# Decoder layer: routed tokens in weight-stationary units of 256, and a re-ordered setup

## The diff under test

- Routed tokens are done in units of 256 rows (`UP`), at least one for each expert, `UNITS = 16 + 8` at most. PE's work on a unit is `unit_up`, `unit_transposes(i + 1)`, `unit_down` on the same unit, in the pattern of the shared groups, without turns. All units of an expert are in one loop; before, the first block stood ahead of it.
- `slots` gets two spare units in place of two spare blocks (132 tiles of 128 rows for 130); the last clearing DMA has 4 tiles for 2.
- b1 of all experts comes by one DMA of 64 rows of 128, is transposed once on PE after `group_up(1)`, copied by ACT to `b1_all`, and used as the bias operand of Gelu. The broadcast DMAs of b1 and DVE's additions are gone.
- SP: load of unit i+2 after the transposes of unit i+1, which now stand between up and down of unit i; then the wait for y of unit i, and its store in the same pass.
- Setup: xk and xq are each loaded by two DMAs of half the columns with a semaphore each, and PE starts on a half; 6 and 8 dummy transposes (`warmed`) on PE ahead of and behind those of ctx; DVE does `moments/variance(0)` after `queries_low(0)`, `normalized_self(0)` and `moments/variance(1)` after `(2)`, `normalized_self(1)` after `(5)`; POOL clears `Q` after chunk `CH_A + 8`, that is, before the values.

```diff
-        def routed_up(e):
+        def unit_up(e):
             place = 1 + e % 2
-            for n in range(2):
-                for ch in range(DC):
-                    at = ch * FF + n * 512
-                    last = split_product(pe, up[:, n, :], (fxh[:, ch, :], fxl[:, ch, :]),
-                                         [wts[:, place, part, at:at + 512] for part in range(2)], ch == 0, ch == 1)
+            for pair in range(4):
+                for k in range(2):
+                    for ch in range(DC):
+                        at = ch * FF + (2 * pair + k) * P
+                        last = split_product(pe, pair_banks[pair][:, k * UP:(k + 1) * UP],
+                                             [wts[:, place, part, at:at + P] for part in range(2)],
+                                             (fxh[:, ch, :], fxl[:, ch, :]), ch == 0, ch == 1)
                 last.then_inc(f["up"], 1)
...
-        def routed_down(e, i):
+        def unit_down(e, i):
             place = 1 + e % 2
-            pe.wait_ge(f["hl"], C + i * 2 + 2)
-            pe.wait_ge(f["y"], C + i)
+            pe.wait_ge(f["y"], C + i * 2)
             for k in range(KF):
+                if k % 2 == 0:
+                    pe.wait_ge(f["hl"], C + i * 4 + k // 2 + 1)
                 at = DC * FF + k * D
-                last = split_product(pe, down_y, (hth[:, k, 0:P], htl[:, k, 0:P]),
-                                     [wts[:, place, part, at:at + D] for part in range(2)], k == 0, k == KF - 1)
-            last.then_inc(f["dn"], 1)
-
-        def routed_turns(i):
...
+                for m in range(2):
+                    rows = slice(m * P, (m + 1) * P)
+                    last = split_product(pe, tile_banks[m], (hth[:, k, rows], htl[:, k, rows]),
+                                         [wts[:, place, part, at:at + D] for part in range(2)], k == 0, k == KF - 1)
+                    if k == KF - 1:
+                        last.then_inc(f["dn"], 1)
...
+            with pe.Fori(begin, end) as i:
                 pe.wait_ge(f["xl"], C + i + 1)
-                routed_up(e)
-                routed_transposes(i + 1)
-                routed_down(e, i - 1)
-                routed_turns(i)
+                unit_up(e)
+                unit_transposes(i + 1)
+                pe.wait_ge(w2_split, e + 1)
+                unit_down(e, i)
...
+        def unit(e, i):                                   # ACT
+            for pair in range(4):
+                unit_gelu(e, i, pair)
+                if pair:
+                    unit_high(i, pair - 1)
+            unit_high(i, 3)
+            unit_x(i + 1)
...
-        with sp.Fori(1, total) as i:
+        with sp.Fori(0, total) as i:
             sp.wait_ge(f["xT"], C + i + 2)
-            load_block(i + 2)
-            sp.wait_ge(f["y"], C + i)
-            store_block(i - 1)
+            load_unit(i + 2)
+            sp.wait_ge(f["y"], C + i * 2 + 2)
+            store_unit(i)
...
+        def warmed(n):
+            for k in range(n):
+                pe.transpose(PQ[3][:, 1, 0:P], ident[:, :], ident[:, :])
...
         for n in range(8):
             queries_low(n)
-            if n == 5:
+            if n == 0:
                 dve.wait_ge(ld["x"], 16)
                 moments(0)
                 variance(0)
+            if n == 2:
+                normalized_self(0)
+                moments(1)
+                variance(1)
+            if n == 5:
+                normalized_self(1)
...
-                pool.wait_ge(p_pe, CH_VW)
+                pool.wait_ge(p_pe, CH_A + 8)
```

More of the change, by code:

```diff
@@ L246, in decoder_layer @@
     htl = reg.place("htl", [P, KF, GN], F32R)
[L247 to L251, removed]
+    xf_sb = reg.place("xf_sb", [P, 2, D], F32)
+    fxh = reg.place("fxh", [P, DC, UP], F32R)
+    fxl = reg.place("fxl", [P, DC, UP], F32R)
+    y_sb = reg.place("y_sb", [P, 2, D], F32)
     e8 = [reg.place(f"e8_{i}", [P, NT, E], F32) for i in range(2)]
@@ L691, in _ @@
                 load_half(e + 1, 1)
[L693 removed]
+        total = pool.value_load(ends[0:1, E - 1:E], min_val=E, max_val=UNITS)
         pool.wait_ge(f_st, total * 16 + C)
@@ L1450, in routed @@
-        def routed(i):
-            routed_gelu(i, 0)
-            routed_x(i + 1)
-            routed_gelu(i, 1)
-            for n in range(2):
-                act.wait_ge(f["hT"], C + i * 2 + n + 1)
-                copy(hth[:, 4 * n:4 * n + 4, 0:P], down_t[:, n, :].rearrange("p (a n) -> p a n", a=4)).then_inc(f["hh"], 1)
-        act.wait_ge(rt_done, 1)
-        total = act.value_load(ends[0:1, E - 1:E], min_val=2 * E, max_val=BLOCKS)
-        routed_x(0)
-        with act.Fori(0, total) as i:
-            routed(i)
@@ L1463, in _, with unit_gelu, unit_high @@
-        act.wait_ge(f["dn"], C + total)
+        def unit_gelu(e, i, pair):
+            act.wait_ge(f["up"], C + i * 4 + pair + 1)
+            for k in range(2):
+                half = pair_banks[pair][:, k * UP:(k + 1) * UP]
+                at = e * KF + 2 * pair + k
+                nc.scalar.activation(half, half, ACT.Gelu, bias=b1_all[:, at:at + 1]).then_inc(f["act"], 1)
+        def unit_high(i, pair):
+            act.wait_ge(f["act"], C + i * 8 + 2 * pair + 2)
+            act.wait_ge(f["dn"], C + i * 2)
+            copy(hth[:, 2 * pair:2 * pair + 2, :].rearrange("p k n -> p (k n)"), pair_banks[pair]).then_inc(f["hh"], 1)
@@ new lines, in unit_x @@
+        def unit_x(i):
+            act.wait_ge(f["xT"], C + i + 1)
+            copy(fxh[:, :, :].rearrange("p c n -> p (c n)"), ffn_x).then_inc(f["xh"], 1)
+        def unit(e, i):
[5 more added lines that the diff above has]
+            unit_x(i + 1)
+        act.wait_ge(rt_done, 1)
+        act.wait_ge(b1_made, 1)
+        unit_x(0)
+        begin = 0
+        for e in range(E):
+            end = act.value_load(ends[0:1, e:e + 1], min_val=e + 1, max_val=UNITS)
+            with act.Fori(begin, end) as i:
+                unit(e, i)
+            begin = end
@@ new lines, in unit @@
+        def unit(e, i):
+            for pair in range(4):
+                dve.wait_ge(f["hh"], C + i * 4 + pair + 1)
+                less_high(htl[:, 2 * pair:2 * pair + 2, :].rearrange("p k n -> p (k n)"), pair_banks[pair],
+                          hth[:, 2 * pair:2 * pair + 2, :].rearrange("p k n -> p (k n)")).then_inc(f["hl"], 1)
+            unit_split(i + 1)
+            dve.wait_ge(f_st, i * 16 + C)
+            for m in range(2):
+                dve.wait_ge(f["dn"], C + i * 2 + m + 1)
+                dve.tensor_tensor(y_sb[:, m, :], tile_banks[m], b2_all[:, e % 2, :], ALU.add).then_inc(f["y"], 1)
```

178 lines of the change are left out of this document (75 added, 103 removed).

## What the kernel has to compute

```python
x = x + attn(norm(x))            # 16 heads of 16, each token sees a window of 64 keys
x = x + xattn(norm(x), ctx)      # 16 heads of 64 over 77 context rows of width 192
x = x + ffn(norm(x))
# ffn:
h_shared = gelu(xf @ shared_w1 + shared_b1) @ shared_w2 + shared_b2   # 256 -> 1024 -> 256
routing = softmax(xf @ router_w + router_b)                          # 8 experts
sel_w, sel_idx = top_k(routing, 2); sel_w /= sum(sel_w) + 1e-9
for e in range(8):
    h = gelu(xf @ exp_w1[e] + exp_b1[e])
    residual += combine[:, e:e+1] * (h @ exp_w2[e] + exp_b2[e])
```

## The kernel as it stood

| | us |
|---|---|
| median of 3 runs | 755.13 |
| the profiled execution | 751.12 |
| its span, first to last instruction | 749.2 |
| PE busy in it | 699.1 |
| PE weight loads | 637.5 |
| DVE, ACT, POOL busy | 463.5, 451.3, 394.5 |

### Profiler output for the unedited kernel

The page is one execution under the profiler, slowest core; times in us unless marked ns, Lnnn a source line. Parts: engine busy times, 40 slices in busy tenths (PEclk is TensorE's granted clock), DMA queues, the critical chain, the costliest instruction groups (busy, mean ns, idle before and its releaser), DMA issues.

```text
span 749.2 us, 17240 instructions
## 1 busy us (share of the span) xinstructions
PE 699.1 (93%) x5337; PEld 637.5 (85%) x5337; DVE 463.5 (62%) x1117; ACT 451.3 (60%) x1579; POOL 394.5 (53%) x400
## 2 busy tenths in 40 slices
PE   6798999899987998999997899999999999999998
PEld 6687888788767888999887799899989999989997
DVE  3756777577764786999955455455545554544654
ACT  3436888577886876777743555555555555545462
POOL 7213666476665538777746937987078000005640
PEclk9999999899999999999999999999999999999999
DMA  9337545354506980000431343564243111113430
GB/s 286 100 94 234 138 129 143 85 142 128 143 15 230 383 307 35 28 24 26 149 106 50 131 150 134 192 213 151 97 127 129 40 42 35 43 35 92 128 100 28
DMA packets 95040, 90.68 MB, mean 121 GB/s; under 512 B 32523, under 2 KB 86181, under 8 KB 94981
## 3 DMA queue, kind: packets, MB, share of 16 engines
q1 hardware_dynamic: 84741, 60.56, 26.4%
q0 software_dynamic: 8640, 29.23, 11.7%
q10 hardware_dynamic: 1600, 0.15, 0.2%
HBM read 53.35 MB, written 36.57 MB: 120 GB/s over the span
## 4 chain that ended last, share of the span: by engine, by line
PE 66%; DVE 12%; issue 6%; SPq 5%; POOL 5%; DMA 3%; ACT 3%; DVEq 0%; POOLq 0%; ACTq 0%
PE PQ L276 12%; PE PQ L277 12%; PE PQ L278 12%; SPq L419 4%; PE PQ L899 4%; PE PQ L1163 4%; PE PQ L840 3%; PE PQ L887 2%; PE PQ L1098 2%; PE PQ L1100 2%; PE PQ L1099 2%; PE PQ L915 2%; PE PQ L820 2%; POOL prob L560 2%; PE PQ L880 1%
## 5 line engine op out<-in xcount | busy, mean ns | idle before, releaser
L276 PE MATMUL PQ<-wts,hth 128*128 128x256 f32 x424 | 124.5, 294 | 1.9 <-DVE htl L1474 1.9
L277 PE MATMUL PQ<-wts,hth 128*128 128x256 f32 x424 | 120.1, 283 | 0.0
L278 PE MATMUL PQ<-wts,htl 128*128 128x256 f32 x424 | 119.3, 281 | 0.0
L1474 DVE TENSOR_TENSOR htl<-PQ,hth 128x512 fp32r<-128x512 f32 x106 | 69.1, 687 | 51.1 <-ACT hth L1206 50.8
L560 POOL TENSOR_TENSOR prob<-prob,rden 128x512 f32<-128x512 f32 x64 | 67.1, 1048 | 54.1 <-DVE rden L1604 52.1
L1371 ACT ACTIVATE prob<-PQ,negm 128x77 f32<-128x77 f32 x240 | 74.5, 365 | 34.5 <-DVE negm L1772 34.5
L1285 ACT ACTIVATE prob<-PQ,negm 128x128 f32<-128x128 f32 x256 | 90.6, 385 | 4.1 <-DVE negm L1598 2.0
L1206 ACT ACTIVATE hth<-PQ 128x512 fp32r<-128x512 f32 x106 | 58.6, 598 | 50.2 <-PE PQ L1163 50.1
L1444 ACT ACT_TABLE_LOAD x37 | 47.5, 1283 | 62.0 <-DVE PQ L1933 62.0
L276 PEld LDWEIGHTS PQ<-wts,hth 128*128 128x128 f32 x424 | 80.4, 190 | 2.4 <-issue 1.9
L277 PEld LDWEIGHTS PQ<-wts,hth 128*128 128x128 f32 x424 | 81.0, 191 | 0.0
(11 more groups left out here) (241 smaller groups left out, 2121.9 us busy)
## 6 DMA issues: line engine op xcount, KB each, us to landing
slots<-zeros SPq DMA_DIRECT2D x16, 1024.0 KB, 9.9
raw<-in_L_ffn_exp_w_dram POOLq DMA_DIRECT2D x16, 1024.0 KB, 5.8
Q<-turned_q SPq DMA_DIRECT2D x96, 64.0 KB, 2.3
K<-turned_k SPq DMA_DIRECT2D x48, 128.0 KB, 2.5
xf_sb<-slots SPq DMA_DIRECT2D x39, 128.0 KB, 2.0
slots<-y_sb SPq DMA_DIRECT2D x37, 128.0 KB, 1.7
turned_q<-flat_q SPq DMA_DIRECT2D x32, 128.0 KB, 2.4
turned_k<-flat_k SPq DMA_DIRECT2D x8, 512.0 KB, 3.1
```

Source lines behind the costliest of these rows:

```text
L276: pe.matmul(o, lh, rh, start=start, stop=False)
L277: pe.matmul(o, lh, rl, start=False, stop=False)
L278: return pe.matmul(o, ll, rh, start=False, stop=stop)
L1474: return dve.tensor_tensor(o, whole, high.bitcast(F32), ALU.subtract)
```

## Measured

The kernel now needs 2.6% less time.

The changed kernel takes 736.33 us (median of 4 runs, 734.35 to 737.09); the kernel before, in 4 runs, 755.05 (753.06 to 755.81). The ratio is 0.9744, 95% interval [0.9712, 0.9775]: 19 us or 2.6% faster. The forecast was 731.8 (723 to 742). The profiled execution took 734.35 us, span 732.6, for 751.12 and 749.2.

A forecast was written before the change was run, and what follows sets the result against it. The routed stage was taken as bound by PE. Terms 18.2 - 0.7 + 2.7 + 2.6 + 0.5 = 23.3 us, taken from the median of 755.13, gave 731.8 us, range 723 to 742.

The forecast's parts named there:

- end stage: From the first matmul of group 2 to the end of the span: given no term in the sum.
- Units: Routed stage: 20 units of 256 at 11.77 us replace 37 blocks, 236.6 us for 255.0; 18.2 us gain taken.
- the margin of 0.2 us: In each routed unit: low 0 is done at 5.8 us, down starts at 6.0, so no stall; bounds 0 and 0.5 a unit.
- The loads ahead: SP's row loads for the routed units: no gain expected, since they were in time already.
- Setup, first part: Start of PE on xk: halves and dummy transposes let it start earlier and run faster; 2.7 us gain, ends 1.1 and 4.0.
- the lower end: xk's start: dummies hold PE to 5.6 us, records stay at 0.23, done at 13.0; 1.1 us gained.
- Clock after the idle time: Setup, PE's 8 matmul records after its idle time: less idling may keep the clock up; 0.5 us gain taken.
- Setup, second part: From the first product at 16.45 to 37.13: normalisations moved into the chunks bring the values earlier; 2.6 us gain, bounds 1 and 3.
- Clearing: POOL's last clearing DMA before the first scatter grows by 256 KB: 0.7 us lost, bounds 0 and 1.4.
- Units paced by ACT and DVE: Rival, routed units: down waits for low 0 in each unit, some 8 us lost, 739.8 us; chance 0.12.
- a clock that falls under the units: Rival, routed units: granted clock falls; from 0.91 on the gain is gone, at 0.85 the time is 773; chance 0.04.
- the setup gives little: Rival, setup: dummies don't help and the collision comes along, 2.1 us for 5.8, 735.5 us; chance 0.17.

The follow-up runs named there:

- e5: The kernel before, unchanged, run and profiled once more: 759.07 us, ratio 0.9988 to the kernel before; from group 2 to the end 87.3 us.
- e1: The kernel before with the setup edits alone, blocks of 128 and clearing as before: 754.15 us, ratio 0.9956 to the kernel before.
- e13: The changed kernel with the old order of DVE's normalisations, all else as changed, run once for its trace: 747.57 us.
- e2: The changed kernel with the setup hunks undone, so routed units and longer clearing alone: 744.51 us, ratio 0.9827 to the kernel before.
- e3: The changed kernel with each of the 32 gathers replaced by a plain load of the same bytes (wrong rows): 724.74 us, ratio 0.9577 to the kernel before.
- e6: The changed kernel with gathers whose indices run in order, bringing neighbouring (wrong) rows: 736.52 us, ratio 0.9682 to the kernel before.
- e4: The changed kernel with 64 tiny matmuls on PE ahead of group 2: 738.23 us, ratio 0.9754 to the kernel before.
- e10: The changed kernel with PE's groups 2 to 6 as a loop, with five further DMAs on POOL's queue: 738.86 us, ratio 0.9801 to the kernel before.
- e8: The changed kernel with all 32 gathers in one row, without waits for the groups (BURST 16): 762.56 us, ratio 1.004 to the kernel before.
- e11: The changed kernel with gathers of three tiles for each group in place of four (BURST 3): 728.68 us, ratio 0.9684 to the kernel before.
- e12: The changed kernel with BURST 3 and each tile's pair of gathers behind its own wait: 726.38 us, ratio 0.9555 to the kernel before.

## Looking back

### Why the prediction was right, and where not

The time was inside the range and 4.5 us above the forecast, but the profiles' 16.7 us of gain are not made up as forecast, and that the time came so near is in part luck: larger gains in the setup met a loss of 10 us that the forecast doesn't have. Gains in us against the first profile of before and against e5's; the first three lines are up to that point, the next two of the stage alone, and the sum is that of the last three:

| | forecast | against the first | against e5's |
|---|---|---|---|
| L829/L837 | 5.3 | 7.85 | 4.7 |
| first scatter | 5.1 | 8.3 | 2.7 |
| first routed matmul | 5.1 | 9.4 | 2.8 |
| routed stage | 18.2 | 17.2 | 16.5 |
| end stage | 0 | -10.0 | 3.2 |
| sum | 23.3 | 16.7 | 22.5 |

- **Units.** Right in count and kind: 20, PE busy throughout, no wait for `htl`, weights in time at experts 2 and 3. A unit takes 11.85, not 11.77, which is 1.6 over 20; the gain is 17.2 for 18.2. The table load in each unit, on which the margin of 0.2 us rested, isn't there in 17 of the 20: a safer margin than I had reckoned, and no gain, since PE sets the pace. The loads ahead gained nothing visible: there was no wait for rows before or after.
- **Setup, first part.** 4.1 for 2.7: the upper bound. I had split the records between the two rates; they ran at the fast one. The row that I lacked, transposes alone ahead of matmuls, is there now, and it does not bear out the lower end. That end holds by the Trainium skill, "TensorE: Matmul & The Clock Gate", section "PE-mode transpose", by which the dummies should not have counted. Nine profiles of ten say otherwise, though the tenth looks as the rule has it.
- **Clock after the idle time.** PE's wait ahead of L837 is 1.55 for 4.92 us, and the 8 matmuls behind it take 1.89 for 3.01: 1.1, of which I had taken 0.5. It doesn't come in every execution: in e1, with the same order, the wait is 1.64 and the 8 matmuls take 3.18.
- **Setup, second part.** 3.8 in the first comparison, for 2.6 (bounds 1 to 3); 0.6 against e5. Half of the mechanism was the named one: with 0.40 the normalisation is over before the clearing starts at 21.14. What I took for a fixed price, 2.01 for 0.40, comes in two of four executions. The other half I had missed: I put WTl's end at 13.3 us after the first product, "bound by ACT, as before", but 1.4 of that was ACT's long DMA issue, which the changed kernel's profile doesn't have (0.45). The Trainium skill ("SBUF — State Buffer", section "Who interferes with whom") says that such a pair can lock each other out for a whole instruction, so that which issues first decides. In e5 the normalisation starts 1.1 us ahead of the clearing and takes 0.40; in e13 it starts 0.7 behind it and takes 1.26, about up to the end of the first of the two clearing instructions (the second starts at 32.4). These agree. The 2.01 decides nothing, as the two starts are 0.06 apart in its records.
- **Clearing.** First scatter at 271.4 for the 274 to 276 named. From L837 to the scatter 242.1 us for 242.6: the 0.7 can't be seen, as this stretch varied from 238 to 244 among the profiles.
- **The step that failed** is the end stage, a term that I put at nothing. I left the 74 us behind group 2 out of the sum, as untouched by the change. They are untouched, and yet they take 83 to 91 in each of the nine other profiles that have the gathers in bursts of eight. (The 11.77 us of a group served well for the units, 11.85; for groups 3 to 5 of the changed kernel it failed.) I also carried over "it lay 4.0 below the median" as a constant, when it was a sign that the profiled execution is not the usual one. It lacked a stall of 13 us that e5 has, and reached group 2 7.3 us later than e5, which hid most of it. The changed kernel's own profile lies 2.0 below its median. None of my rivals had it; what kept the forecast near is, as far as e5's one profile tells, that the runs of before have the stall as well.
- **Rivals.** Units paced by ACT and DVE, and a clock that falls under the units, are both refuted by 219.1 busy us of 219.1 at 1.00. That the setup gives little (2.1) isn't excluded by e1's time, 3.3 us [1.4 to 5.2]. Its trace has 4.7 or 7.9 us up to L837, but at the first scatter only 1.4 are left against e5 (272.67 for 274.05) and 7.0 against the first profile. From e2 to the changed kernel the ratio falls from 0.9827 to 0.9744, some 6 us, but the two intervals touch. So this rival is unlikely, not excluded.

The gather's stall is located and cured, its inner cause is not known. Excluded by runs: the bytes (e3), scattered rows (e6), a shift of PE's code by 64 matmuls (e4), straight code against a loop (e10), the change itself (e5). Left: something that builds up while POOL's indirect DMAs follow one another. Whether plain loads would do the same in a row as long wasn't tried (those of e3 ended after 5.1 us at most), so that the length of the burst and the kind of DMA are not told apart. Nor is it known why the first profile of before escaped, with sixteen gathers in 20 us.

### What to carry to other kernels

A term that the change leaves alone is still a term: compare the profiled execution with the median of the runs, and where it is the fastest of them, ask what the others have that it lacks before its durations go into a sum. When PE idles for "issue" while another engine sends a long row of indirect DMAs, shorten the row and put pauses into it; here three tiles a group for four, and two more waits on semaphores that were already there, gave 10 us, as much as half of the whole change. When one instruction is slow beside another, look what made it late first: here an issue of ACT's that took 1.9 us for 0.45. And an engine that waits at the start can be kept busy cheaply, worth about 2 us here, but in one of ten executions not at all.

### What the runs showed of the hardware

- Indirect DMAs of 128 rows by 1 KB, each 1.25 us apart on POOL, slow PE after about 9 us, down to one matmul in 2.1 to 3.5 us (e8). Bursts of 10 us cost groups 3 to 5 2.6 to 7.4 us each, with the clock's part in it, of 7.5 us 0.8 (e11), pairs with pauses nothing (e12); the first burst, in group 2, costs its own group at most 0.3. One execution in ten, the first profile of before, had none of this with sixteen in a row.
- PE's records don't always show the start of such a stall: in group 4 they keep a pace of 0.12 us while the signal of the last of these matmuls comes 2 us late, which the profile calls "remote".
- Gelu and copies alternate on ACT in all units and blocks. ACT had a table load in each of the 37 blocks of before, but only in the three units of expert 0 of the 20 after, where I had taken one for each pass.
- The issue of the same small DMA held ACT for 0.45 us in some executions and for 1.5 to 1.9 in others (before, e6, e13).
